# Four small attention layers on one core: the second unit of heads goes through DRAM, and TensorE issues the third scores ahead of the values

### What is the reference?

```python
# B=4, 256 tokens of x, 256 latents, H=256, NH=16 heads of DH=16
h = jnp.concatenate([x, latents], axis=1)               # 512 keys
q = (latents @ q_w + q_b).reshape(b, k_len, NH, DH)
kv = (h @ kv_w + kv_b).reshape(b, p + k_len, NH, DH, 2)
kmat, v = (kv[..., 0], kv[..., 1])
attn = jnp.einsum('bkhd,bnhd->bhkn', q, kmat) / DH
attn = jnp.where(full_mask[:, None, None, :], attn, -jnp.inf)
attn = jax.nn.softmax(attn.astype(jnp.float32), axis=-1).astype(q.dtype)
attn_out = jnp.einsum('bhkn,bnhd->bkhd', attn, v).reshape(b, k_len, H)
attn_out = attn_out @ out_w + out_b + residual          # then an RMS norm and an MLP
```

### Which lines change?

The copies of unit 0 stay as they are. Unit 1 is no longer stacked in the projections: ScalarE issues four stores there (high and low parts of k and of q, 64 partitions each) to DRAM between two of its evictions, and SyncE stacks the unit in attention rounds 0 and 1 with 12 loads from DRAM, of two heads each. The reloads of unit 2 move from rounds 1 to 4 to rounds 2 to 5, the constant rows from 5 to 6, and those of unit 3 from rounds 6 to 9 to rounds 7 to 10. TensorE's and ScalarE's orders of steps in a round are changed as well.

```diff
+class SecondUnit:
+    def __init__(self, core, c):
+        self.q = core.nc.dram_tensor(f"q_second{c.layer}", (2, P // 2, T), F32).ap()
+        self.k = core.nc.dram_tensor(f"k_second{c.layer}", (2, P // 2, B * c.NK), F32).ap()
+    def store(self, eng, parts, sem):
+        for part in range(2):
+            eng.dma_start(self.k[part], parts.k[part][P // 2:P].bitcast(F32).rearrange("c b s t -> c (b s t)")
+                          ).then_inc(sem, 16)
+            eng.dma_start(self.q[part], parts.q[part][P // 2:P].bitcast(F32)).then_inc(sem, 16)
+    def load(self, c, eng, is_k, dst, sem):
+        stack = (self.k if is_k else self.q).rearrange("u (a s d) n -> u s d a n", s=2, d=c.HD)
+        for half in range(2):
+            for n in range(3):
+                rows = slice(half * c.HALF + n * c.HD, half * c.HALF + (n + 1) * c.HD)
+                part = ((0, 0, 1) if is_k else (1, 0, 0))[n]
+                eng.dma_start(dst[rows].bitcast(F32).rearrange("d a b n -> d a (b n)"), stack[part, half]
+                              ).then_inc(sem, 16)
...
@@ pair_projections, SyncE
                 for j in range(4):
                     early.load_head(c, sp, 0, j, q_st[:, 0], k_st[:, 0], z.first_in, "q")
-                for j in range(4):
-                    early.load_head(c, sp, 1, j, q_st[:, 1], k_st[:, 1], z.second_in, "k")
                 sp.wait_ge(z.first_in, c.UNIT)
-                sp.wait_ge(z.second_in, c.UNIT)
+                sp.wait_ge(z.stored, 4 * 16)
@@ pair_projections, ScalarE
                 for g in range(len(groups)):
+                    if g == first_q + 2:
+                        act.wait_ge(z.qk_lo, first_q)
+                        second_unit.store(act, early, z.stored)
                     high(g)
-                act.wait_ge(z.qk_lo, first_q)
-                for j in range(4):
-                    early.load_head(c, act, 1, j, q_st[:, 1], k_st[:, 1], z.second_in, "q")
@@ pair_attention
-    pe_steps = steps("S0 E0 E1 S1 M0 E2 E3 P0 P1 E4 E5 S2 P2 P3 S3 E6 E7 X0")
-    act_steps = steps("E0 E1 E2 E3 E4 E5 O0 E6 E7")
+    pe_steps = steps("S0 E0 E1 S1 M0 E2 E3 E4 S2 P0 P1 P2 P3 S3 E5 E6 X0 E7")
+    act_steps = steps("E0 E1 E2 E3 E4 O0 E5 E6 E7")
     dve_steps = steps("S0 M0 S1 S2 S3 X0")
...
-                    if first is not None and 1 <= first <= 4:
-                        late.load_head(c, sp, 2, first - 1, *slots[2], unit_in[0])
-                    if first == 5:
+                    if first in (0, 1):
+                        second_unit.load(c, sp, first == 0, slots[1][first == 0], unit_in[0])
+                    if first is not None and 2 <= first <= 5:
+                        late.load_head(c, sp, 2, first - 2, *slots[2], unit_in[1])
+                    if first == 6:
                         constant_rows()
-                    if first is not None and 6 <= first <= 9:
+                    if first is not None and 7 <= first <= 10:
                         sp.wait_ge(z.st_done, NE * B)
-                        late.load_head(c, sp, 3, first - 6, *slots[0], unit_in[1])
+                        late.load_head(c, sp, 3, first - 7, *slots[0], unit_in[2])
...
-                    if n == 0 and b == 0 and g >= 2:
-                        pe.wait_ge(unit_in[g - 2], (c.UNIT + 4 * 16, c.UNIT)[g - 2])
+                    if n == 0 and b == 0 and g >= 1:
+                        pe.wait_ge(unit_in[g - 1], (c.STACKED, c.UNIT + 4 * 16, c.UNIT)[g - 1])
```

More of the change, by code:

```diff
@@ L1280, in __init__ @@
         self.HALF, self.MASK_ROW, self.MAX_ROW = P // 2, 3 * self.HD, 3 * self.HD + 1
-        self.UNIT = 24 * 16
+        self.UNIT, self.STACKED = 24 * 16, 12 * 16
 class HeadParts:
@@ L1304, in load_head, with pair_projections @@
                               self.q[(1, 0, 0)[n]][at:at + c.HD].bitcast(F32)).then_inc(sem, 16)
-def pair_projections(core, c, late, q_st, k_st, v_st):
+class SecondUnit:
[15 more added lines that the diff above has]
+                              ).then_inc(sem, 16)
+def pair_projections(core, c, late, second_unit, q_st, k_st, v_st):
     nc, L = core.nc, c.layer
@@ L1317, in pair_projections @@
         names = ("tile_turned", "x_hi_done", "x_lo_done", "qk_done", "qk_hi", "qk_lo", "v_done", "v_out",
-                 "ones_set", "rows_in", "first_in", "second_in")
+                 "ones_set", "rows_in", "first_in", "stored")
         z = type("Semaphores", (), {n: st.sem(n) for n in names})
@@ L1738, in _, with pair_attention @@
                 rounds(body)
-def pair_attention(core, c, late, o_all, q_st, k_st, v_st):
+def pair_attention(core, c, late, second_unit, o_all, q_st, k_st, v_st):
     nc, L = core.nc, c.layer
@@ L1774, in pair_attention @@
         z = type("Semaphores", (), {n: st.sem(n) for n in names})
-        row_in, unit_in = st.slot_sems("row_in", 2), st.slot_sems("unit_in", 2)
+        row_in, unit_in = st.slot_sems("row_in", 2), st.slot_sems("unit_in", 3)
         k_third = st.sb("k_third", [P, 2, B, 2 * S], F32R)
@@ L1793, in constant_rows @@
                                      k_first[m:m + 2].bitcast(F32).rearrange("o a b n -> o (a b n)")
-                                     ).then_inc(unit_in[0], 16)
+                                     ).then_inc(unit_in[1], 16)
                         sp.dma_start(q_new[m:m + 1].bitcast(F32).rearrange("o a b t -> o (a b t)"),
                                      q_first[m:m + 1].bitcast(F32).rearrange("o a b t -> o (a b t)")
-                                     ).then_inc(unit_in[0], 16)
+                                     ).then_inc(unit_in[1], 16)
                 def body(first, second, third, fourth):
@@ L2077, in small_layer @@
                 late = HeadParts(st, "late")
-                pair_projections(core, c, late, q_st, k_st, v_st)
-                pair_attention(core, c, late, o_all, q_st, k_st, v_st)
+                second_unit = SecondUnit(core, c)
+                pair_projections(core, c, late, second_unit, q_st, k_st, v_st)
+                pair_attention(core, c, late, second_unit, o_all, q_st, k_st, v_st)
             project_out(core, f"o{layer}", c, o_all, wo, bo, a_tok, 3 if layer == 2 else None)
```

### Where does the old version spend its time?

How to read it: one execution, slowest core, us unless ns; L and a number is a source line. 1 busy time by engine, 2 the same in 40 slices (tenths; PEclk the granted TensorE clock), 3 DMA queues, 4 the chain that set the end, 5 groups by cost and what they waited for, 6 DMA issues and landing times. The chain is left out here.

```text
span 1410.1 us, 27518 instructions
## 1 busy us (share of the span) xinstructions
PE 1220.5 (87%) x9162; PEld 1000.8 (71%) x9162; DVE 998.0 (71%) x2232; ACT 730.3 (52%) x1644; POOL 495.7 (35%) x649
## 2 busy tenths in 40 slices
PE   4899999999599999998698688869599949588869
PEld 4799999998599999997597344558377738244458
DVE  5688887887687878887654587574488864577574
ACT  4466665566465566666422376441266623266541
POOL 2754454553464544441240000030299920000030
PEclk9899999999899999999799599979799989599989
DMA  4110101000211101100207661020640016662020
GB/s 148 50 29 29 31 30 30 30 22 1 101 31 31 31 23 29 30 15 0 94 1 107 81 73 20 13 76 17 206 101 2 3 49 100 78 70 32 13 64 30
DMA packets 56353, 67.76 MB, mean 48 GB/s; under 512 B 7596, under 2 KB 49374, under 8 KB 54178
## 3 DMA queue, kind: packets, MB, share of 16 engines
q1 hardware_dynamic: 55036, 64.83, 21.7%
q10 hardware_dynamic: 1214, 1.62, 0.6%
HBM read 42.07 MB, written 4.99 MB: 33 GB/s over the span
## 5 line engine op out<-in xcount | busy, mean ns | idle before, releaser
L1825 ACT ACTIVATE s_probT<-s_st_ps 128x512 f32<-128x512 f32 x256 | 136.9, 596 | 105.3 <-PE s_st_ps L1899 105.2
L1840 DVE TENSOR_REDUCE s_mx<-s_s_ps 128x2 f32<-128x1024 f32 x128 | 154.2, 1216 | 40.1 <-PE s_s_ps L1885 40.1
L804 ACT ACTIVATE a_prob<-a_s_ps,a_negmax 128x257 f32<-128x257 f32 x256 | 119.2, 476 | 92.1 <-DVE a_negmax L894 92.0
L743 POOL TENSOR_TENSOR x_v_hi<-a_v_sum,x_one 128x512 fp32r<-128x512 f32 x60 | 63.2, 1053 | 242.5 <-DVE a_v_sum L883 242.4
L368 POOL MEMSET r_power<- 128x8 f32 x3 | 0.3, 105 | 389.8 <-POOLq L1952 356.3
L1631 POOL TENSOR_SCALAR s_below<-s_masked,s_mx 128x256 f32<-128x256 f32 x256 | 118.5, 483 | 27.9 <-DVE s_mx L1659 27.7
L909 DVE TENSOR_TENSOR a_pT_lo<-a_t_ps,a_pT_hi 128x512 fp32r<-128x512 f32 x128 | 88.3, 690 | 35.8 <-ACT a_pT_hi L817 34.2
L894 DVE TENSOR_REDUCE a_negmax<-a_s_ps 128x2 f32<-128x514 f32 x128 | 87.0, 688 | 24.3 <-PE a_s_ps L951 22.4
L1659 DVE CUSTOM_DVE_ANT_0 s_masked<-s_s_ps,l_mask 128x256 f32<-128x256 f32 x256 | 90.7, 421 | 15.4 <-PE s_s_ps L1696 15.4
L817 ACT ACTIVATE a_pT_hi<-a_t_ps 128x512 fp32r<-128x512 f32 x128 | 76.8, 600 | 46.0 <-PE a_t_ps L1005 42.9
L1912 PE MATMUL s_ox_ps<-s_probT,l_v_st 128*17 128x256 f32 x1024 | 74.9, 415 | 19.8 <-ACT s_probT L1825 19.3
(11 more groups left out here) (272 smaller groups left out, 3998.7 us busy)
## 6 DMA issues: line engine op xcount, KB each, us to landing
x_wqk_raw<-L_xattn_wq SPq DMA_DIRECT2D x32, 128.0 KB, 2.2
x_wqk_raw<-L_xattn_wk SPq DMA_DIRECT2D x32, 128.0 KB, 2.3
x_wv_raw<-L_xattn_wv SPq DMA_DIRECT2D x16, 256.0 KB, 3.0
a_wo_raw<-L_xattn_wo SPq DMA_DIRECT2D x16, 256.0 KB, 3.3
l_k_st<-p_early_k_hi SPq DMA_DIRECT2D x32, 128.0 KB, 4.5
l_k_st<-k_stack SPq DMA_DIRECT2D x16, 192.0 KB
l_q_st<-q_stack SPq DMA_DIRECT2D x12, 192.0 KB
x_vbias<-L_xattn_bias_v SPq DMA_DIRECT2D x2, 1024.0 KB, 4.8
```

Of the source, the lines that this page charges most:

```text
L804: nc.scalar.activation(prob[:, n % 2, qt, 0:NK], s_ps[:, n % 2, qt, 0:NK], ACT.Exp, bias=negmax[:, n % 2, qt:qt + 1], accum_out=den[:, n % ...
L1825: nc.scalar.activation(probT[:, third % 2, n // 4, n // 2 % 2, n % 2], st_ps[:, u % 3], ACT.Exp, scale=c.scale).then_inc(z.exp_done, 1)
L1840: nc.vector.tensor_reduce(mx[:, i % 2, qt, a::2], s_ps[:, n % 2], AX.X, ALU.max).then_inc(z.max_done, 1)
```

### What were the times without the change?

| | before |
|---|---|
| time, median of 3 runs (lowest to highest) | 1406.93 us (1403.75 to 1407.74) |
| the profiled execution: time, span | 1411.85 us, 1410.1 us |
| TensorE matmul busy | 1220.5 us, 87% |
| VectorE busy | 998.0 us, 71% |
| ScalarE busy | 730.3 us, 52% |
| granted TensorE clock, mean | 0.932 |
| copies of k and q into the stacks in the projections, both layers | 48 of 128 KB, 48 of 64 KB |
| layer 1: first such copy issued, first score product of the attention | 750.8 us, 785.4 us |

### Faster or slower?

Faster: a run takes 1.6% less time than it did.

The changed kernel takes 1385.78 us, median of four runs (1381.81 to 1387.83), against 1407.34 us before in the same comparison: a ratio of 0.9842 with a 95% interval from 0.9805 to 0.9879. That is 21.6 us less.

What follows compares the result with a forecast made beforehand. TensorE's idle time at the hand-over and waits inside attention rounds of layers 1 and 3 were taken to matter: 1406.9 - 18 (hand-over) - 12 (rounds) + 10 (early-round delay) = 1387 us, range 1370 to 1402.

Steps and rivals of the forecast that it cites:

- The hand-over: Projections to attention, layers 1 and 3: 3.9 MB left at about 155 GB/s end near 776, some 9 us per layer, 18 in all.
- The low clock level behind the hand-over: After TensorE's idle time before the attention: the clock level of 0.50 that followed was counted for nothing.
- The round: Steady attention round: scores ahead of the values fill TensorE's 0.74 us wait, 6.54 to 6.1 us, 12 us in all.
- VectorE's idle time in a round: Steady attention round: VectorE's 0.89 us gap moves to the fourth scores, which still stand behind all values.
- The delay of the early rounds: Attention rounds 0 and 1: first maxima row waits behind 1.6 MB of loads, 5 us lost per layer, 10 in all.
- later reloads: Attention, after the first loads: later reloads keep the queue full, so the delay of 5 us per layer stays.
- The other side: Early attention rounds: loads at 80 GB/s delay every row, 20 us per layer, gap only moves, 1415 us; chance of slower 0.11.

### Why was the prediction right, and where a term was off?

**Main cause.** The kernel is faster by 21.6 us for two reasons that add up within the noise. The new order of steps alone, without the detour, brought 15.3 us (1408.17 to 1392.83). Before, TensorE stood 13 times per attention for some 0.7 us ahead of the value products until VectorE had written the negated maxima; 12 of these waits are now filled with scores. The detour through DRAM alone brought 5.6 us (1408.17 to 1402.58): in the changed kernel it cut TensorE's idle time at the two hand-overs, from the projections to the attention, from 28.6 to 9.9 us and gave 10.7 us of that back in waits for the first maxima row, which a DMA writes beside the q blocks. By these idle times it should have brought 8.0 us; where the rest went is open.

**The size of the whole** was met to 1.2 us, and part of that is luck. The order was forecast at 12 us and brought 15.3; the detour was forecast at 18 - 10 = 8 us and brought 5.6. The two errors nearly cancel.

**The hand-over** was forecast to end 9 us earlier per layer, because 3.9 MB of traffic were left of 4.6 and would run at 155 GB/s. Layer 1's projections went from 43.6 to 34.6 us, layer 3's from 47.3 to 36.3, and the average rate of layer 1 came out at 154 GB/s. The size and the sum are right (the amount before is more exactly 24 x 128 KB + 24 x 64 KB = 4.72 MB). That the average met 155 is partly luck, as it hides windows of 5 us at 74 GB/s (751 to 756 us) and at 219 (756 to 761). Bytes at a fixed rate are not the whole mechanism. With the four stores issued a second time, to DRAM that nobody reads, 1.57 MB more cost at most 5.2 us in layer 1, and in the 5 us around the point where TensorE ran out of work (772.7) the DMA engines of the changed kernel were only partly used while SyncE issued one small copy after another, as this window shows (granted clock, DMA share and GB/s are the last three numbers):

```profile
770.00:775.00 5.00, 2.74 (x23) 2.54 (x22) 1.98 (x3) 0.00 (x0) 0.00 (x0) 1.00 0.64 105
```

Whether issue or bytes set the end there stays open. The low clock level behind the hand-over was put at nothing. It did stay (granted clock 0.50 from 780 to 800 us, before and after), and its price in the comparison was small: with the detour alone the way to the fourth negated maxima took 31.5 us instead of 26.3, and 5.1 us of that are the wait for the row.

**The round.** With the fifth score step of a quad and the third maxima scores ahead of the values, a steady round of the attention was forecast to shrink from 6.54 to 6.1 us, for 12 us in all. The direction and mechanism are right and the term was mis-sized: a round takes 5.88 us. VectorE's idle time in a round, of which the forecast moved all 0.89 us to another place, fell from 0.89 + 0.19 us to 0.51. That is 0.66 us a round. With the order alone the way from the attention's start to the last negated maxima in layer 1 fell from 107.6 to 96.0 us, that is by 11.6; some 3 us of these come from two rounds of the kernel before that ran in part at the low clock level (8.1 us instead of 6.55, and 7.5 where layer 3 took 6.1), and 8.6 from the order.

**A term that was missing** is what happens after the last negated maxima. With the new order that stretch takes 17.5 us in layer 1, where it took 13.5, and 17.5 in layer 3, where it took 15.0: 4.0 and 2.5 us given back. Most of it is the clock. The granted clock there is 0.81 as a mean, between the levels of 2.4 and 1.2 GHz, where it was 1.00 and 0.89. In two places the new order ran this stretch at 1.00 (layer 1 with the stores issued twice, layer 3 with the smaller loads first), and it took 14.2 us there, so the order itself costs 0.7 us of the 4.0 in layer 1 and the clock 3.3. The kernel before lost time at such a clock too, but in other places: a round in mid-attention at 0.79 took 8.09 us instead of 6.55. So the larger part of this is a loss that moved. TensorE had run at the full level, with work in every round, before the clock fell in either kernel. With one score step put back ahead of the output's transposes the stretch ran at 1.00 in both layers and took 14.3 us, but as the changed kernel's own order was seen at either level, it is not shown that the swap is the cause. I have no explanation for where the clock falls.

**The delay of the early rounds** was forecast at 5 us per layer, since the first maxima row would wait behind 1.6 MB of loads. The waits were 4.9 and 5.8 us, and in layer 1 it stood at 5.1 us without the new order. The size is right and one reason is not: the row does not wait because it shares a queue. Issued on ScalarE's own queue it held TensorE for 9.7 us, longer than before, because more loads were then already under way, and for 10.0 us behind its issue not one of its packets had started. With the smaller loads first the wait went to the second row and became 9.4 us. The wait goes with what the DMA engines have in hand when the row is issued. The forecast also said that later reloads would keep delaying rows; after the first row TensorE has no such wait in layer 1.

**The other side** of the forecast, loads at 80 GB/s and 20 us per layer, did not come: the DMA engines moved 123 to 146 GB/s in that stretch.

### What carries over to other kernels?

When copies hold up a stage's end, look at what is needed first: a unit that is not used for four rounds can leave in a few wide stores and come back under work, but a small urgent transfer issued meanwhile waits for much of what was already handed to the DMA engines, whatever queue it is on. So count the bytes in flight at that moment rather than the queues. Issuing the bulk loads only after the urgent row, or in small portions, would follow from this, and was not tried here as such.

In a fixed order of steps, compare what each engine waits for at one point with what could already run: here a new order of a few steps, with scores moved ahead of the values, was worth more than twice the traffic change (15.3 against 5.6 us). Check the first and last rounds apart from the steady ones, as 2.5 to 4 us a layer were lost there that no steady round shows, and compare the granted clock of a stretch in several runs before its time is put down to an edit.

### What did the runs show of the hardware that I had not expected?

- A maxima row of a few KB on an otherwise unused queue released its reader only 12.7 us after issue, with the DMA share at 0.96 to 1.05; for the first 10.0 us none of its packets had started.
- Stores of 64 partitions to DRAM together with small copies moved 272 GB/s, where SBUF-to-SBUF copies of 16 partitions alone, with a full DMA share, moved 107 in one window and 182 in another.
- Issuing a DMA is not free when many are under way: eight stores held ScalarE for 13.4 us.
- The granted clock after the last maxima was 0.81 in some places and 1.00 in others for the same instructions in the same order, 17.5 against 14.2 us; no run here shows what decides it.
